# One change in a kernel of clustering and window attention: first image normalised by VectorE, idle transpositions behind waits, an argmax a superstep earlier, another order on ScalarE

## The chip, the cores and the metric

The kernel runs on the 8 cores of one Trainium2 chip. The batch of 32 images is split, 4 to a core, and the cores exchange nothing. The time is that of the slowest core, in microseconds (us). The engines of a core are TensorE (PE, its weight loads PEld), VectorE (DVE), ScalarE (ACT), GpSimd (POOL) and the queue of SyncE (SP), which issues most transfers. TensorE's clock has two levels, 1.2 and 2.4 GHz; the profile gives the granted clock as a share of the higher one.

## The reference, cut to what matters

`x` is (32, 192, 56, 56), all in f32. Two layers, each after a group normalisation (32 groups) and each added to its input.

```python
# layer 0: 8 heads of 32 channels, folds of 28x28, 4 centres (2x2 pooled) in each fold
xq, val = conv1x1(gn(x), W1, b1), conv1x1(gn(x), Wv, bv)      # split into heads and folds
cn, xn  = centres / |centres|, xq / |xq|
sim  = sigmoid(beta + alpha * cn . xn)                         # 4 centres x 784 pixels
mask = one_hot(argmax(sim, over the 4 centres));  sim *= mask
agg  = (sim . val + centre_values) / (mask.sum() + 1)
x    = x + conv1x1(sim^T . agg, W2, b2)
# layer 1: attention over a 7x7 window, 6 heads of 32 channels, with a bias table
q, k, v = conv1x1(gn(x), qkv);   attn = softmax(q . k(window) + bias)
x    = x + conv1x1(attn . v(window), proj)
```

## The kernel before, in words

Every engine runs the same list of supersteps `g`. An image's attention is 37 supersteps (`SS`), and the first layer of the next image is laid beside it, so one period is 37 supersteps; the first 37 (`g` below 0) have image 0's first layer alone, and the last period has attention alone.

Attention works on bands of 8 rows and on "duos", two units of (band, window column, head pair). A superstep `g` has two duos: TensorE makes their scores (`scores`, line 1156), VectorE adds the bias and takes maxima (`maxima`, line 738), ScalarE takes exponents (`exponents`, line 583) into `prob`, and in the next superstep VectorE divides by the row sums (lines 968 and 972). Two supersteps later TensorE turns them (`turn`, line 1167) and ScalarE copies them to `probT` (`copy_turned`, line 591), and three later TensorE multiplies with the values (`attend`, line 1133). TensorE's order in a superstep is scores, attend, turn, then side jobs.

Side jobs (`JOBS`, made by `cluster_jobs`, `attention_jobs`, `plan`) are filled by TensorE into two banks in turn, `psX[INDEX % 2]`, and emptied by the engine that `emptier` names: job n may only be filled when job n - 2 has been emptied. They are the second layer's products `qk` (part 0 queries of pairs 0 and 1, part 1 keys, part 2 both of pair 2; ScalarE into `qwin`, lines 630 and 636, VectorE into `kpad`, lines 807 and 812), `v` (into `vst`, line 645) and `proj` (line 817), and the first layer's jobs: `shift` and `mean` (group statistics, lines 1025 to 1035), `centres`, `spread`, `pixels` (weights for the cosines), 28 `feat` (ScalarE squares the features into `sq` and copies the cosines, lines 652 and 654) and 14 `tok` (transposed tokens into `xT`, line 861), then `sums` to `gout` and 16 `out0`.

The first layer, in order. VectorE sums pixels into `psums` as the four parts of the image land; `shift` makes a stand-in for the mean; ScalarE squares about it (`squares`, line 617, eight times); `mean` gives mean and variance; GpSimd raises to the power -1/2 (line 523); VectorE makes pooled centres, and GpSimd inverts their norms (line 549). GpSimd normalises the image chunk by chunk (`chunk`, 7 chunks, four instructions each, line 534). VectorE sums each token's squares (line 916). The norms are inverted by GpSimd (`inverse_norms`, line 543) for images 1 to 3; for image 0 by ScalarE's square root (line 714) and VectorE's reciprocal. The argmax runs in two parts (`PARTS`, chunks 0 to 3 and 4 to 6) of four stages: cosines, ScalarE's exponent (line 682), minima (four instructions, lines 779 to 785), firsts (788, 791), masks (794, 796). Their supersteps stand in a line of constants:

```python
COSINES, MINIMA, FIRSTS_OF, MASKS = (18, 23), (20, 24), (21, 25), (22, 25)
```

TensorE fills time with idle transpositions of the identity (line 1186), whose counts by superstep are in `WARM`; they wait for nothing and nobody reads them. ScalarE's order in a superstep is: both exponents of duo 0, copy of turned duo 0, attention output, the argmax exponent, the jobs that `early` picks by a table of costs (those within the first 20), copy of turned duo 1, both exponents of duo 1, the other jobs, then squares.

## Time and profile before

| what | value |
|---|---|
| median of 3 runs | 1033.7 us (1032.2 to 1034.35) |
| profiled execution, its own time | 1035.17 us |
| its span, slowest core (4) | 1033.4 us; the other cores 1017.7 to 1030.4 |
| PE, DVE, ACT, POOL busy, share of the span | 90%, 65%, 62%, 20% |
| mean granted clock, cores 0 to 7 | 0.975, 0.975, 0.983, 0.976, 0.972, 0.981, 0.980, 0.990 |
| start, until the first scores | 139.0 us |
| periods with images 0, 1, 2, 3 in attention | 236.6, 238.9, 239.0, 179.9 us |

All rows are from the slowest core, and times in them count from its first instruction. A busy time is one in which an instruction of the engine was under way; matmuls overlap, so TensorE's is not its peak. An idle time in brackets is that of the engine just before the instruction, with what ended it.

### The profile page before, as it was taken

The numbers are of one execution on the slowest core, as the hardware profiler recorded it, in microseconds if no ns is written. First come the engines' busy times: TensorE is split into PE (matmuls) and PEld (weight loads), VectorE is DVE, ScalarE is ACT, GpSimd is POOL, SyncE is SP. The second block draws the span as 40 slices with busy tenths as digits, with TensorE's granted clock in tenths as the row PEclk, the third lists the DMA queues.
The fourth block names the chain that finished last, engine by engine and source line by source line (L and its number), as shares of the span: only waits on it lengthen the run. The fifth ranks groups of instructions, "written<-read, shape, count | busy, mean of one in ns | idle before, by whom it ended". The sixth has DMA issues, their size and how long they took to land.

```text
span 1033.4 us, 28130 instructions; the slowest of 8 cores (1017.7 to 1033.4 us)
## 1 busy us (share of the span) xinstructions
PE 930.4 (90%) x10810; PEld 620.9 (60%) x10810; DVE 674.5 (65%) x2209; ACT 638.3 (62%) x2065; POOL 204.8 (20%) x183
## 2 busy tenths in 40 slices
PE   0788898999989999999989999999998999999987
PEld 0556555666666666666666566666666575666654
DVE  5346567645677768655577768755586767566673
ACT  3142349555566769565655768755655776777784
POOL 3330000265620000245730000226640000000000
PEclk9997999999999999899999999899999999999998
DMA  7130031202104042203015041222013031122230
GB/s 178 25 91 18 1 74 38 53 17 63 44 16 95 28 103 55 57 7 78 16 37 102 15 98 46 52 39 52 8 45 69 15 77 34 46 59 56 59 66 28
DMA packets 58861, 53.15 MB, mean 51 GB/s; under 512 B 10196, under 2 KB 55960, under 8 KB 58728
## 3 DMA queue, kind: packets, MB, share of 16 engines
q1 hardware_dynamic: 57380, 50.64, 21.3%
q8 instruction: 87, 1.43, 0.6%
q10 hardware_dynamic: 1348, 0.71, 0.4%
q14 instruction: 46, 0.38, 0.1%
HBM read 31.11 MB, written 20.28 MB: 50 GB/s over the span
## 4 chain that ended last, share of the span: by engine, by line
PE 70%; ACT 12%; DVE 11%; issue 5%; DMA 1%; SPq 0%; POOL 0%; ACTq 0%; DVEq 0%; POOLq 0%
PE bank L1167 11%; PE bank L1060 9%; PE bank L1156 9%; PE bank L1022 9%; PE bank L1008 8%; PE bank L1133 7%; PE bank L1016 6%; PE bank L1109 5%; ACT prob L583 4%; ACT probT L591 3%; DVE msc L738 2%; PE bank L1186 2%; DVE prob L972 2%; DVE nrm L916 1%; ACT sq L617 1%
## 5 line engine op out<-in xcount | busy, mean ns | idle before, releaser
L583 ACT ACTIVATE prob<-msc,nmx 128x196 f32<-128x196 f32 x588 | 263.4, 452 | 207.2 <-PE bank L1167 134.1
L738 DVE CUSTOM_DVE_ANT_0 msc<-bank,bmask 128x196 f32<-128x196 f32 x588 | 177.0, 357 | 92.2 <-PE bank L1156 90.6
L591 ACT ACTIVATE probT<-bank 112x512 f32<-112x512 f32 (+1 forms) x296 | 166.4, 578 | 2.3 <-PE bank L1167 1.8
L1167 PE MATMUL bank<-id_s,prob 128*112 128x128 f32 x1176 | 163.1, 283 | 0.0
L972 DVE TENSOR_TENSOR prob<-prob,rden 128x784 f32<-128x784 f32 x148 | 144.4, 976 | 5.1
L1008 PE MATMUL bank<-xband,qk_s 96*128 96x448 f32 x336 | 143.9, 558 | 0.4 <-DVE kpad L807 0.4
L1156 PE MATMUL bank<-kpad,qwin 32*64 32x196 f32 x2352 | 134.9, 340 | 3.8 <-DVE nmx L738 3.1
L1167 PEld LDWEIGHTS bank<-id_s,prob 128*112 128x112 f32 x1176 | 126.5, 135 | 14.0 <-issue 0.8
L1060 PE MATMUL bank<-wq,xtok 97*112 97x288 f32 x448 | 125.9, 418 | 8.2 <-DVE xT L861 3.7
L543 POOL TENSOR_TENSOR nrm<-nrm,nhalf 112x16 f32<-112x16 f32 x42 | 120.8, 2891 | 34.4 <-DVE nrm L916 34.4
L1133 PE MATMUL bank<-probT,vring 112*32 112x64 f32 (+1 forms) x4704 | 107.5, 225 | 19.6 <-ACT probT L591 18.7
L1156 PEld LDWEIGHTS bank<-kpad,qwin 32*64 32x64 f32 x2352 | 75.5, 131 | 77.4 <-issue 60.6
L1133 PEld LDWEIGHTS bank<-probT,vring 112*32 112x32 f32 (+1 forms) x4704 | 76.9, 111 | 70.5 <-issue 37.1
L583 ACT ACTIVATION_READ_ACCUMULATOR prob<-msc,nmx 128x1 f32 x588 | 112.5, 191 | 0.0
L1060 PEld LDWEIGHTS bank<-wq,xtok 97*112 97x112 f32 x448 | 75.2, 179 | 47.0 <-DVE xT L861 8.0
L652 ACT ACTIVATE sq<-bank 112x256 f32<-112x256 f32 x112 | 42.7, 381 | 89.6 <-PE bank L1060 88.7
L1022 PE MATMUL bank<-ochan,pt_s 128*128 128x448 f32 x224 | 96.4, 556 | 1.6 <-ACT ochan L611 1.0
L817 DVE SCALAR_TENSOR_TENSOR xbuf<-bank,cols,xbuf 96x448 f32<-96x448 f32 x56 | 37.8, 679 | 88.9 <-PE bank L1022 88.9
L534 POOL TENSOR_SCALAR xtok<-xbuf,rstd,nmr 97x224 f32<-97x224 f32 (+1 forms) x112 | 62.9, 574 | 162.2 <-DVE xT L861 144.1
L523 POOL TENSOR_TENSOR rstd<-veps,half 96x2 f32<-96x2 f32 x8 | 5.6, 695 | 421.9 <-DVE veps L829 421.9
L617 ACT ACTIVATE sq<-xbuf,nshift 96x784 f32<-96x784 f32 x64 | 60.6, 946 | 41.9 <-DVE nshift L837 25.6
L1008 PEld LDWEIGHTS bank<-xband,qk_s 96*128 96x128 f32 x336 | 60.7, 195 | 39.7 <-issue 37.9
(134 smaller groups left out, 1040.0 us busy)
## 6 DMA issues: line engine op xcount, KB each, us to landing
vring<-value_map SPq DMA_DIRECT2D x256, 73.5 KB
value_map<-vst SPq DMA_DIRECT2D x56, 168.0 KB
out<-xbuf SPq DMA_DIRECT2D x56, 168.0 KB, 2.3
xbuf<-in_x SPq DMA_DIRECT2D x12, 672.0 KB, 5.9
xbuf<-in_x SPq DMA_DIRECT2D x4, 336.0 KB, 7.7
mask_scratch<-in_table SPq DMA_DIRECT2D x48, 1.5 KB
wq<-in_w1t ACTq DMA_DIRECT2D x2, 192.0 KB
mask_scratch<-bmask SPq DMA_DIRECT2D x1, 294.0 KB
```

What stands on the lines that cost most here:

```text
L543: nc.gpsimd.tensor_tensor(q, q, nhalf[0:TOK, 0:1].broadcast_to([TOK, 16]), ALU.pow).then_inc(s_root.sem, 1)
L583: last = nc.scalar.activation(prob[:, n % PROBS, j, 0:NK], msc[:, n % SCORED, j, :], ACT.Exp, bias=nmx[:, n % SCORED, j:j + 1], scale=-1.0 ...
L591: nc.scalar.activation(probT[:, d % 2, 0:m], psT[d % 2][0:KA, 0:m], ACT.Copy).then_inc(s_trs.sem, 1)
L617: nc.scalar.activation(junk, xbuf[img % 2][0:HC, t, PIECE * k:PIECE * k + PIECE], ACT.Square, bias=nshift[:, t:t + 1], scale=1.0, accum_ou ...
L738: last = nc.vector.tensor_tensor_reduce(out=msc[:, n % SCORED, j, :], in0=psS[j][:, NK * (n % 2):NK * (n % 2) + NK], in1=bmask[:, pair, :] ...
L972: nc.vector.tensor_tensor(four, four, rden[:, :, None].broadcast_to([128, 4, NK]), ALU.mult).then_inc(s_norm.sem, 1)
L1008: last = mm(ps[:, 0:BAND], qk_s[:, t, 128 * k:128 * k + 128], xband[0:HC, (NBAND * img + b) % 2, t, :], start=(t == 0), stop=(t == 1))
L1022: last = mm(ps[:, 0:BAND], pt_s[:, e, HC * t:HC * t + 128], ochan[:, e, :], start=(e == 0), stop=(e == 1))
L1060: last = mm(ps[0:TOK, 0:D0 + HM], xtok[0:KP[t], c % 2, t, TOK * f:TOK * f + TOK], wq[0:KP[t], t, f // 2, HM * (f % 2):HM * (f % 2) + D0 + ...
L1133: last = mm(psO[0 if four else 1][q0:q0 + DH, 64 * c:64 * c + 64], vring[0:p, (STRIPS * img + ub + k) % VRING, c, v:v + DH], probT[0:p, d ...
L1156: last = mm(psS[j][64 * e:64 * e + 64, NK * (d % 2):NK * (d % 2) + NK], qwin[p0:p0 + DH, (NBAND * img + b) % 3, half, c, :], keys, start=T ...
L1167: last = mm_t(psT[d % 2][0:KA, 256 * j + 128 * k:256 * j + 128 * k + 128], prob[:, (STEPS * img + d) % PROBS, j, KA * k:KA * k + KA], id_s ...
```

## The change

- Image 0's chunks are normalised by VectorE: chunks 0 and 1 after the centre norms, chunk c + 2 after the second `tok` of chunk c. GpSimd inverts image 0's norms too; ScalarE's square roots and the two reciprocals go.
- A dummy square stands at ScalarE's start. The fill of `xbuf[1]`'s row of ones moves from superstep 1 to 12 of image 0, and TensorE waits for four rows instead of five; the fill of `kpad` is behind a signal of its own.
- Idle transpositions: `WARM` is 12, 4, 9, 12 instead of 12, 8, 20, 20, 16, 6, 12, 16; new ones are issued in `spread` and in `sums` of image 0, between waits for the steps of the chain that they accompany.
- The first part's minima, firsts and masks are each one superstep earlier.
- Mean 0 is the last job of its superstep instead of the first, and VectorE no longer takes it ahead of the division; it takes shift 0 ahead instead.
- ScalarE: the first job before the copy of turned duo 1, the second after it, the third between the two exponents of duo 1, the others behind.
- In the last band the queries of pairs 0 and 1 come before pair 2. In the last image VectorE empties the queries of bands 2 to 6.

Left out of the diff: declarations of signals and TensorE's wait for four rows (`s_rows`, as GpSimd's).

```diff
@@ -82,16 +82,13 @@
 MEAN0, CENTRE, CHUNKS, SUMS, OUT, MEAN1, HEAD = 7, 8, 11, 26, 28, 32, 33
-COSINES, MINIMA, FIRSTS_OF, MASKS = (18, 23), (20, 24), (21, 25), (22, 25)
+COSINES, MINIMA, FIRSTS_OF, MASKS = (18, 23), (19, 24), (20, 25), (21, 25)
...
 BANDS = {2: (1, 4), 3: (5, 9), 4: (10, 14), 5: (15, 20), 6: (21, 25)}
-WARM = {-SS + CHUNKS - 2: 12, -SS + CHUNKS - 1: 8, -SS + SUMS - 4: 20, -SS + SUMS - 3: 20, -SS + SUMS - 2: 16,
-        -SS + SUMS: 6, -SS + OUT - 1: 12, -SS + MEAN1: 16}
-COST = {"qk": 15, "v": 13, "proj": 15, "feat": 10, "tok": 6, "out0": 10, "sums": 30, "simT": 7}
@@ -102,7 +99,7 @@
...
     put(ADDED[0] + 1, 0, "shift", 0)
-    put(MEAN0, 0, "mean", 0)
+    put(MEAN0, 2, "mean", 0)
@@ -140,7 +137,9 @@
...
             continue
-        for n, job in enumerate((("qk", b, 1), ("qk", b, 2), ("qk", b, 0), ("v", b, 0), ("v", b, 1))):
+        pairs = (0, 2) if b == NBAND - 1 else (2, 0)
+        for n, job in enumerate((("qk", b, 1), ("qk", b, pairs[0]), ("qk", b, pairs[1]), ("v", b, 0), ("v", b, 1))):
@@ -176,22 +175,21 @@
...
     by = BY[job[0]]
+    if job[0] == "qk" and job[3] == 0 and job[1] == B - 1 and job[2] > 1:
+        return "dve"
     return by if isinstance(by, str) else by[job[3]]
+WARM = {-SS + MEAN0 - 2: 12, -SS + SUMS: 4, -SS + OUT - 1: 9, -SS + MEAN1: 12}
...
 EMPTIED = {job: sum(emptier(j) == emptier(job) for j in ORDERED[:n + 1]) for n, job in enumerate(ORDERED)}
-def early(g):
-    cost, out = 0, []
-    for job in JOBS[g]:
-        cost += COST.get(job[0], 8)
-        if cost <= 20:
-            out.append(job)
-    return out
+def for_scalar(g):
+    return [job for job in JOBS[g] if emptier(job) == "act" or (job[0] == "qk" and job[3] == 2)]
@@ -377,7 +375,7 @@
...
                     if CHUNKS + (6 * c + 2 * h + 1) * FEATS // (6 * TT) + 1 == step]
-        INITS = 9
+        INITS = 8
@@ -509,14 +507,16 @@
...
             nc.gpsimd.memset(pt_s[:, :, C:HC + 128], 0.0).then_inc(s_init.sem, 1)
-            nc.gpsimd.memset(kpad[:, :, :], 0.0).then_inc(s_init.sem, 1)
...
             pool.wait_ge(s_folds.sem, 5)
+            nc.gpsimd.memset(kpad[:, :, :], 0.0).then_inc(s_frames.sem, 1)
+            pool.wait_ge(s_frames.sem, 1)
             pool.wait_ge(s_init.sem, INITS)
-            pool.wait_ge(s_rows.sem, 5)
+            pool.wait_ge(s_rows.sem, 4)
@@ -544,17 +544,21 @@
...
                 inverse_std(img, 0)
-                chunk(img, 0)
+                if img == 1:
+                    pool.wait_ge(s_rows.sem, 5)
+                if img:
+                    chunk(img, 0)
...
                 nc.gpsimd.tensor_tensor(rcn[:, :], cn2[:, :], nhalf[0:16, 0:HEADS0], ALU.pow).then_inc(s_crt.sem, 1)
-                chunk(img, 1)
+                if img:
+                    chunk(img, 1)
                 for c in range(2, TT):
-                    chunk(img, c)
                     if img:
-                        inverse_norms(img, c - 2)
-                if img:
-                    inverse_norms(img, TT - 2)
-                    inverse_norms(img, TT - 1)
+                        chunk(img, c)
+                    inverse_norms(img, c - 2)
+                inverse_norms(img, TT - 2)
+                inverse_norms(img, TT - 1)
@@ -567,23 +571,28 @@
...
             act.wait_ge(s_init.sem, INITS)
+            nc.scalar.activation(sq[:, 0:1], ones[:, :], ACT.Square).then_inc(s_sq0.sem, 1)
+            act.wait_ge(s_sq0.sem, 1)
...
                 act.wait_ge(s_sbias.sem, 2)
-            def exponents(img, d):
+            def exponent(img, d, j):
+                if j >= len(DUOS[d]):
+                    return
...
                 n = STEPS * img + d
-                for j in range(len(DUOS[d])):
-                    last = nc.scalar.activation(prob[:, n % PROBS, j, 0:NK], msc[:, n % SCORED, j, :], ACT.Exp,
-                                                bias=nmx[:, n % SCORED, j:j + 1], scale=-1.0,
-                                                accum_out=den[:, n // 2 % 2, 2 * (n % 2) + j:2 * (n % 2) + j + 1])
-                last.then_inc(s_exp.sem, 1)
+                last = nc.scalar.activation(prob[:, n % PROBS, j, 0:NK], msc[:, n % SCORED, j, :], ACT.Exp,
+                                            bias=nmx[:, n % SCORED, j:j + 1], scale=-1.0,
+                                            accum_out=den[:, n // 2 % 2, 2 * (n % 2) + j:2 * (n % 2) + j + 1])
+                if j == len(DUOS[d]) - 1:
+                    last.then_inc(s_exp.sem, 1)
@@ -655,7 +664,7 @@
...
             for g in range(-SS, END):
-                first = early(g)
+                mine = for_scalar(g)
@@ -666,7 +675,8 @@
...
                 for img, d in now[0:1]:
-                    exponents(img, d)
+                    exponent(img, d, 0)
+                    exponent(img, d, 1)
@@ -680,16 +690,21 @@
...
                             nc.scalar.activation(some, some, ACT.Exp, bias=NBETA, scale=NA).then_inc(s_e.sem, 1)
-                for job in first:
-                    if emptier(job) == "act" or (job[0] == "qk" and job[3] == 2):
-                        empty(job)
+                for job in mine[0:1]:
+                    empty(job)
...
                     copy_turned(img, d)
+                for job in mine[1:2]:
+                    empty(job)
                 for img, d in now[1:2]:
-                    exponents(img, d)
-                for job in JOBS[g]:
-                    if job not in first and (emptier(job) == "act" or (job[0] == "qk" and job[3] == 2)):
-                        empty(job)
+                    exponent(img, d, 0)
+                for job in mine[2:3]:
+                    empty(job)
+                for img, d in now[1:2]:
+                    exponent(img, d, 1)
+                for job in mine[3:]:
+                    empty(job)
@@ -707,11 +722,7 @@
...
                             squares(own, 2 * PIECES + 2 * n, [(n // 2, 2 * (n % 2))])
-                    for part, (lo, hi) in enumerate(PARTS):
-                        if own == 0 and k == COSINES[part] - 1:
-                            act.wait_ge(s_nd.sem, 2 * hi)
-                            nc.scalar.activation(nrm[:, 32 * lo:32 * hi], nrm[:, 32 * lo:32 * hi], ACT.Sqrt).then_inc(s_norms.sem, 1)
@@ -729,6 +740,17 @@
...
                 last.then_inc(s_xband.sem, 1)
+            def chunk(c):
+                for t in range(2):
+                    for fh in range(2):
+                        src = rows(xbuf[0][0:KP[t], t, :])[:, FOLD * fh + TR * c:FOLD * fh + TR * c + TR, :]
+                        dst = xtok[0:KP[t], c % 2, t, 2 * TOK * fh:2 * TOK * fh + 2 * TOK]
+                        last = nc.vector.tensor_scalar(dst.rearrange("p (f r c) -> p f r c", f=2, r=TR),
+                                                       src.rearrange("p r (f c) -> p f r c", f=2),
+                                                       rstd[0:KP[t], 0, t:t + 1], nmr[0:KP[t], 0, t:t + 1], ALU.mult, ALU.add)
+                last.then_inc(s_xtok.sem, 1)
@@ -764,14 +786,7 @@
...
                 if stage == "cosines":
-                    if img:
-                        dve.wait_ge(s_root.sem, s_root.at(img - 1, 2 * hi))
-                    else:
-                        dve.wait_ge(s_norms.sem, part + 1)
-                        nc.vector.tensor_scalar(norms, norms, 1.0e-12, None, ALU.max).then_inc(s_inverse.sem, 1)
-                        dve.wait_ge(s_inverse.sem, 2 * part + 1)
-                        nc.vector.reciprocal(norms, norms).then_inc(s_inverse.sem, 1)
-                        dve.wait_ge(s_inverse.sem, 2 * part + 2)
+                    dve.wait_ge(s_root.sem, s_root.at(img, 2 * hi))
@@ -802,7 +817,11 @@
...
                     b = job[2]
-                    if job[3] == 1:
+                    if job[3] == 0:
+                        windows = ps[:, 0:BAND].rearrange("p (r n c) -> p n r c", n=NBAND, c=QB)
+                        dst = qwin[:, (NBAND * img + b) % 3, 0, :, :].rearrange("p n (r c) -> p n r c", c=QB)
+                        nc.vector.tensor_scalar(dst, windows, SCALE, SBIAS[0], ALU.mult, ALU.add).then_inc(done, 1)
+                    elif job[3] == 1:
@@ -860,6 +879,8 @@
...
                         .then_inc(done, 1)
+                    if img == 0 and h == 1 and c + 2 < TT:
+                        chunk(c + 2)
@@ -929,6 +950,9 @@
...
                         .then_inc(s_cn2.sem, 1)
+                    if img == 0:
+                        chunk(0)
+                        chunk(1)
@@ -946,6 +970,8 @@
...
             for g in range(-SS, END):
+                if g == -SS + HEAD:
+                    dve.wait_ge(s_frames.sem, 1)
@@ -956,9 +982,9 @@
...
                     maxima(img, d)
-                for job in JOBS[g]:
-                    if job[0] == "mean":
-                        empty(job)
+                urgent = [job for job in JOBS[g] if job[0] == "mean" and job[2] == 1 or job[0] == "shift" and job[2] == 0]
+                for job in urgent:
+                    empty(job)
@@ -974,11 +1000,11 @@
...
                 for job in JOBS[g]:
-                    if emptier(job) == "dve" and job[0] != "mean":
+                    if emptier(job) == "dve" and job not in urgent:
...
                     after_jobs(*lay)
-                if g == -SS + 1:
+                if g == -SS + CHUNKS + 1:
@@ -990,6 +1016,11 @@
...
             mm, mm_t = nc.tensor.matmul, nc.tensor.transpose
+            def warm(n):
+                for _ in range(n):
+                    mm_t(psS[0][:, 0:128], id_s[:, :], id_s[:, :])
@@ -1042,6 +1073,11 @@
...
                 elif kind == "spread":
+                    if img == 0:
+                        pe.wait_ge(s_csq.sem, 1)
+                        warm(4)
+                        pe.wait_ge(s_cn2.sem, 1)
+                        warm(8)
@@ -1067,6 +1103,15 @@
...
                     if img == 0:
+                        pe.wait_ge(s_nd.sem, 2 * TT)
+                        warm(8)
+                        pe.wait_ge(s_root.sem, 2 * TT)
+                        warm(5)
+                        pe.wait_ge(s_e.sem, 2)
+                        for step in range(8, 15):
+                            warm(5)
+                            pe.wait_ge(s_chain.sem, step)
+                        warm(3)
@@ -1181,9 +1226,7 @@
...
                 if g in WARM:
-                    for _ in range(WARM[g]):
-                        mm_t(psS[0][:, 0:128], id_s[:, :], id_s[:, :])
+                    warm(WARM[g])
```

## Rows read from the trace of the kernel before

**Rows 1.** Stretches: start, a middle period. Busy (count) per engine, PEclk, DMA, GB/s.
```profile
0.00:139.00 139.00, 93.56 (x519) 65.90 (x519) 66.41 (x151) 40.78 (x104) 27.59 (x48) 0.93 0.27 64
375.60:614.50 238.90, 225.75 (x2680) 150.17 (x2679) 165.30 (x549) 156.81 (x514) 59.06 (x45) 0.98 0.23 53
```

**Rows 2.** Order of time, the start. Start us, length us, instruction, idle before.
```profile
13.57 0.45 PE L1032 MATMUL bank<-psums,g_s 96*96 96x2 f32 x2 [13.57 <-DVE xbuf L982]
...
15.32 1.28 ACT L617 ACT_TABLE_LOAD   x1 [15.32 <-DVE nshift L834]
...
25.40 0.49 PE L1027 MATMUL bank<-ssq,g_s 96*96 96x8 f32 x2 [5.89 <-ACT sq L617]
...
32.37 1.63 POOL L549 TENSOR_TENSOR rcn<-cn,nhalf 16x8 f32<-16x8 f32 x1 [2.51 <-DVE cn L930]
...
34.88 2.82 PE L1186 MATMUL bank<-id_s 128*128 128x128 f32 x12
34.99 0.74 DVE L849 TENSOR_TENSOR cbd<-bank,cmask_s 128x16 f32<-128x16 f32 x8 [0.55 <-PE bank L1047]
...
40.18 2.11 PE L1060 MATMUL bank<-wq,xtok 97*112 97x288 f32 x8
```

**Rows 3.** Tiles `id_s` and `xbuf`, 0 to 30 us. ns min/median/max, starts.
```profile
L563 ACTq DMA_DIRECT2D id_s<-in_ident x1: 449/449/449, 1.2 to 1.2; - x1
...
DMA to landing us min/median/max: 9.3/9.3/9.3
...
L408 SPq DMA_DIRECT2D xbuf<-in_x x4: 387/447/1049, 0.7 to 2.2; - x4
...
DMA to landing us min/median/max: 7.3/11.5/14.6
```

**Rows 4.** Lines 543 and 727, whole execution. ns min/median/max, starts.
```profile
L543 POOL TENSOR_TENSOR nrm<-nrm,nhalf x42: 2887/2890/2896, 215.7 to 770.0; 112x16 f32<-112x16 f32 x42
...
L727 DVE TENSOR_SCALAR xband<-xbuf,rstd,nmr x56: 416/503/515, 126.7 to 955.8; 97x448 f32<-97x448 f32 x28, 96x448 f32<-96x448 f32 x28
```

**Rows 5.** Order of time, the first argmax's end.
```profile
86.52 0.28 ACT L714 ACTIVATE nrm<-nrm 112x96 f32<-112x96 f32 x1 [1.84 <-DVE nrm L916]
...
89.35 0.71 ACT L682 ACTIVATE cosv<-cosv,derived 112x384 f32<-112x384 f32 x1 [1.25 <-DVE cosv L776]
...
94.85 0.65 PE L1074 MATMUL bank<-pooledT,fsel_s 16*128 16x193 f32 x1 [4.75 <-issue]
```

**Rows 6.** Stretches around the first sums, columns as in rows 1.
```profile
83.80:94.50 10.70, 6.30 (x59) 6.06 (x56) 9.33 (x18) 3.33 (x6) 0.00 (x0) 1.00 0.00 0
94.50:104.70 10.20, 9.76 (x130) 7.07 (x131) 2.49 (x8) 0.00 (x0) 0.00 (x0) 0.50 0.01 2
```

**Rows 7.** TensorE's waits, 375.6 to 614.5 us: total, times, longest.
```profile
PE bank L1133 <- ACT probT L591: 3.0, 4, 1.3
PE bank L1066 <- ACT vst L645: 1.7, 2, 1.2
PE bank L1027 <- ACT sq L617: 1.3, 1, 1.3
...
PE bank L1066 <- ACT qwin L630: 0.8, 1, 0.8
```

**Rows 8.** Order of time, end of superstep 19 to 21, image 1.
```profile
510.29 0.56 DVE L861 COPY xT<-bank 112x386 f32<-112x386 f32 x1 [1.66 <-PE bank L1067]
...
518.54 0.67 DVE L779 TENSOR_REDUCE nrm<-cosv 112x128 f32<-112x512 f32 x1
...
520.23 0.95 DVE L785 RECIPROCAL nrm<-nrm 112x128 f32<-112x128 f32 x1
```

**Rows 9.** Stretches of supersteps 7 and 24, columns as in rows 1.
```profile
410.90:415.30 4.40, 2.79 (x59) 2.12 (x58) 3.67 (x13) 4.33 (x13) 0.00 (x0) 1.00 0.47 112
415.30:422.20 6.90, 6.76 (x57) 3.76 (x58) 3.14 (x17) 3.45 (x12) 0.69 (x1) 0.51 0.07 18
538.20:541.60 3.40, 3.40 (x14) 3.35 (x15) 1.15 (x2) 2.45 (x8) 0.00 (x0) 0.50 0.01 2
```

8 lines of the change are left out of this document (4 added, 4 removed).

## The prediction

> **What bounds the kernel now.** I read the views in this order: busy time by stage, then the granted TensorE clock, then who waited for whom inside one period of 37 supersteps, then the order of time at the few places that the diff touches. The stages are the start (0 to 139 us, image 0's first layer, no attention yet), three periods of some 239 us in which attention of one image runs beside the first layer of the next, and a last period of 180 us with attention alone. In a middle period TensorE is busy 225.75 of 238.90 us [rows 1]: it sets the pace, and all that can be won there without removing matmuls is its 13.15 us of idle time and what a low clock costs. In the start it is busy 93.56 of 139.00 us, at a mean clock of 0.93, so 45 us are open: here a chain of small steps sets the end, and the change mostly works on it.
>
> **The start, up to the first feature matmul.** Before, TensorE's first product (the "shift") starts at 13.57 us; it waited for VectorE's fill of a row of the second image buffer [rows 2]. The change moves that fill (line 982) to a later superstep and lowers the wait to four rows. What is late next is the identity matrix, which was issued at 1.20 and took 9.3 us to land, so 10.5 us [rows 3]. The shift and its copy then end near 11.2. ScalarE's eight squares follow. Before, a table load of 1.28 us began at 15.32 and ended at 16.60, and the product that needs the last square ran at 25.40 [rows 2], so the eight squares take 8.8 us. The load now hangs on a dummy square made while ScalarE has nothing else: 11.2 + 8.8 = 20.0 us. The four parts of image 0 don't undo this: the last was issued at 2.2 and the slowest took 14.6, so by 16.8 us [rows 3], before the seventh square (11.2 + 6.6 = 17.8) reads it. Gain 25.4 - 20.0 = 5.4; I take 5.2, for the shift now also goes ahead of the second part's sums on VectorE.
>
> The rest of this stretch: VectorE now normalises chunks 0 and 1 (eight instructions of 224 elements) between the centre norms and the step that waits for GpSimd's power of 1.63 us [rows 2]. That shape isn't in the trace on VectorE. Nearest is line 727, 448 elements in 503 ns, so half of it, 0.25, as the low bound, and 0.50 as the high one (no cheaper for being shorter) [rows 4]. At 0.25 it is 2.0 us against 1.63 and the handshake: 0.3 us late; at 0.50, 2.3 us late. I take 0.25, because such instructions are limited by elements at this size. Against that, the twelve idle transpositions at 34.88, which took 2.82 us [rows 2], stood in front of the "pixels" products; VectorE's eight small products, which "pixels" needs, began at 34.99 and were done at 35.73 [rows 2]. They are now four and eight, put in front of the wait instead of behind it, and the eight after "pixels" are gone. That gives 2.0 us. Net 1.7. The first feature product comes at 40.18 - 5.2 - 1.7 = 33.3.
>
> **From there to the sums.** This took 94.85 - 40.18 = 54.7 us [rows 2, 5]. Square roots and their reciprocals go, and with them ScalarE's switches of tables: four loads as the one at 15.32 stand at lines 714 and 682, two of them in TensorE's way, so -2.6. In their place GpSimd raises fourteen slices to the power -1/2 at 2.89 us each, as it did for the other images [rows 4]: 40.5 us in all, about the length of the seven chunks, so it just keeps up. At the end: before, 94.85 - 86.52 = 8.3 us from the start of the root to the sums; now 2.9 + 0.6 for the product + 5.5 from the exponent on (89.35 to 94.85) [rows 5] = 9.0, +0.7. And the first part's minima, now a superstep earlier, fall between chunk 5's copies: +2.7, worked out below. Net +0.8, so sums at 33.3 + 54.7 + 0.8 = 88.8.
>
> **After the sums** 34 idle transpositions become 25; at 2.82/12 = 0.235 us cold, nine are 2.1 us, and about half of them stood on the path: -1.0. The start is shorter by 5.2 + 1.7 - 0.8 + 1.0 = 7.1 us.
>
> **The clock and the idle transpositions.** Between 83.8 and 94.5 us TensorE ran 59 products in 6.30 us, 56 of them idle transpositions, and then nothing; the clock was 1.00 throughout, the level of 2.4 GHz; then it fell to 0.50 (1.2 GHz) for 10.2 us, over the sums [rows 6]. So transpositions hold the clock here. The new ones are woven between the steps of the argmax, some 40 of them: at full clock 4.3 us within 9 us of chain, hidden; if the clock is low 40 x 0.21 = 8.4 us, still within it, but the part after the exponent (38, 7.8 us) isn't covered by 5.5: 2.3 us late. I take neither gain nor loss: the sums were cold before too.
> The Trainium skill (TensorE: Matmul & The Clock Gate, Part 4: PE-mode transpose) says that the full clock doesn't engage for transposes, which don't count as work in the same way. By that rule they would be useless here and stand in the way. Rows 6 speak against it.
>
> **The periods, each of images 0 to 2.** TensorE's waits in one of them stand in [rows 7].
> - The mean of image n+1 (step 7) goes behind the query product. TensorE waited 1.3 us there for ScalarE's last square; the product, which lasts about as long, covers that. Behind it, ScalarE now empties the query bank before copying the second turned probabilities, so TensorE's next attention products wait; such waits are 0.75 each now (3.0 in 4), and I take 0.6. Net -0.7. VectorE no longer takes the mean first; what waits for it is GpSimd's power and the centres in step 8, with a superstep to spare.
> - ScalarE empties a bank before the second copy and between exponents. The waits for `vst` (1.7) and `qwin` (0.8) end: -2.5. Exponents come up to 4 us later in crowded steps; the division that needs them is a superstep later on VectorE, which hides it. With the cover gone it would be the first rival.
> - Steps 22 to 24: the last band's query products change places and the masks (1.4 us on VectorE) move to step 21, so the maxima of step 23 are no longer behind them. Of the 3.0 us for `probT` I give half: -1.5.
> - The minima of the first part move from the end of step 20 to the end of step 19. There VectorE is free only at 510.29 + 0.56 = 510.85, when the scores of step 20 are ready. The chain of four takes 518.54 to 521.18 = 2.65 us [rows 8]. Behind it queue the maxima, the division, two sums and the token copy whose bank TensorE's next feature product needs. Before, the chain filled time in which VectorE had nothing. +2.7.
> Sum -2.0 per period, -6.0 for three.
> - The clock. While TensorE was busy 2.79 of 4.40 us (410.9 to 415.3) the clock was full; then it was 0.51 for 6.9 us [rows 9]. This comes once per period; without the wait for the mean I expect it not to come in two periods of three. It costs between 0 and half of 6.9; half of that half, 1.7, for work of others then sets the pace. With 0.75 of the falls gone: 3 x 1.3 = 3.9. After step 24's waits it falls for 3.4 us more [rows 9], at most 1.7 each; one of three gone: 1.7.
>
> **Last period.** VectorE takes five query banks of 0.6 us each from ScalarE. TensorE waits there for `probT`, in steps without any bank: 0.
>
> **Sum.** 7.1 + 6.0 + 3.9 + 1.7 = 18.7 us. The profiled execution took 1035.17 us (span 1033.4 and 1.8 around it), 1.5 above the median of 1033.7. 1035.2 - 18.7 = 1016.5 in its own terms, and 1033.7 - 18.7 = 1015.0 against the median: 1015.
>
> **Rivals.**
> A. The chain in step 20 hides, and the clock never falls in the periods: 8 us more, 1007. For it: TensorE gets ahead elsewhere. Against: VectorE is in order and the token copy is behind the chain.
> B. Only the start gains. What TensorE saves at the banks comes back as waits for `probT`, which is behind the emptying now: 1033.7 - 7.1 = 1027.
> C. The gated transpositions don't hold the clock and stand in the way: 2.3 us at the argmax, 2 to 3 at the first chunk, run at the low clock: 1020.
> D. Slower, by one mechanism: the second copy of turned probabilities waits on ScalarE for a bank that TensorE fills last, and TensorE's next attention products wait for the copy. Those waits are 0.75 us each now, in four supersteps of a period [rows 7]. Some 14 supersteps of a period (11 to 21 and 33 to 35) get the new order in full, 42 in three; with one such wait in each it is 31.5 us, less the 18.7: 1046. It decides from 18.7 / 42 = 0.45 us each. For it: the last bank is filled as the superstep ends. Against: the scores and the first half of the attention products run ahead of the need.
>
> **Chances.** Forecast 0.50, A 0.20, B 0.10, C 0.10, D 0.07, and 0.03 for a clock that falls oftener and makes it slower. A measurement of this kernel can't tell 0.2% (2 us) from no change. Faster 0.88 (all but D, the 0.03 and a little of B), same 0.04, slower 0.08. The forecast's own range is 1008 to 1022; with A at its low end and B at the high one it is 1004 to 1027.
>
> **What would show it.** The shift at 10.5, the mean's second product near 20, features at 33, sums at 89, first scores at 132. In step 7 no wait at the mean; none for `vst` and `qwin`; a wait of 3 us for `xT` in step 20; fewer falls of the clock at step 7. It is wrong if waits for `probT` grow in the crowded steps, or if the clock falls at step 20 instead.

## The result and the profile after

The changed kernel takes 1022.36 us (median of 4 runs, 1022.06 to 1023.5), the kernel before 1032.95 in the same comparison. The ratio is 0.9898, interval 0.9881 to 0.9915: faster by 10.6 us, where 18.7 were forecast. The time lies in the range of the prediction (1004 to 1027), 7.4 us above its point. In the medians of the experiments an execution in the chip's slower state (cores of one die or of both at a lower clock, and the time longer) is left out, where the expectations count one in: they have 1002.9 for e1 and 1008.3 for e8, the text 1002.7 and 1007.3.

The profiled execution took 1022.38 us; its slowest core is core 2 with a span of 1020.6 (1033.4 before, in an execution 2.2 us above its median: so the spans differ by more than the medians). Its parts beside those of before:

| part | before | after | difference | forecast |
|---|---|---|---|---|
| start, up to the mean's second product | 25.40 | 20.42 | -5.0 | -5.2 |
| from there to the first feature product | 14.78 | 14.35 | -0.4 | -1.7 |
| from there to the sums | 54.67 | 62.34 | +7.7 | +0.8 |
| from the sums to the first scores | 44.2 | 42.7 | -1.5 | -1.0 |
| three periods | 714.4 | 703.2 | -11.2 | -11.6 |
| last period | 179.9 | 177.6 | -2.3 | 0 |
| span | 1033.4 | 1020.6 | -12.8 | -18.7 |

The periods came out at the forecast sum; the start, from which 7.1 us were to come, gave nothing (139.0 to 139.8, and 137.0 in the mean of the eight cores before and after). The sum of the periods is right only because errors of both signs cancel, as the supersteps show (image 1, us before and after): step 7 8.16 and 4.83, steps 11 to 18 together 65.5 and 63.5, step 20 9.65 and 13.41, step 23 5.14 and 4.50, step 24 8.47 and 6.11, step 3 5.60 and 6.53.

First the stretches of the kernel after, with the columns of [rows 1]: the start, a middle period, a stretch behind the wait in step 20, and two parts of the stretch in which TensorE ran only idle transpositions.

```profile
0.00:139.80 139.80, 99.06 (x513) 68.06 (x513) 72.58 (x175) 35.44 (x99) 54.53 (x34) 0.91 0.28 64
372.70:607.50 234.80, 221.57 (x2676) 147.92 (x2675) 165.47 (x549) 157.60 (x514) 59.26 (x45) 0.99 0.24 54
...
510.60:514.00 3.40, 3.40 (x6) 1.62 (x5) 0.17 (x1) 0.91 (x4) 3.40 (x2) 0.50 0.37 96
...
90.30:94.20 3.90, 3.89 (x18) 3.49 (x19) 2.98 (x6) 0.89 (x3) 0.00 (x0) 0.50 0.00 0
94.20:97.10 2.90, 2.90 (x27) 2.75 (x25) 1.77 (x4) 0.00 (x0) 0.00 (x0) 1.00 0.00 0
```

TensorE's idle time in the period is 13.2 us, as much as in [rows 1]; what fell is its busy time, from 225.75 to 221.57 for the same instructions, which is time at the low clock. The waits of that period (total, times, longest), which answer to [rows 7], show how the idle time was exchanged:

```profile
PE bank L1178 <- ACT probT L600: 3.6, 7, 0.9
PE bank L1096 <- DVE xT L880: 2.9, 1, 2.9
...
PE bank L1102 <- ACT vst L654: 0.3, 1, 0.3
```

The mean's 1.3 us are gone, `vst` fell from 1.7 to 0.3, and a wait of 2.9 for `xT` is new. It is this one, in the order of time of step 20, which answers to [rows 8]:

```profile
502.55 0.56 DVE L880 COPY xT<-bank 112x386 f32<-112x386 f32 x1 [1.66 <-PE bank L1103]
503.02 0.68 DVE L794 TENSOR_REDUCE nrm<-cosv 112x128 f32<-112x512 f32 x1
...
504.72 0.95 DVE L800 RECIPROCAL nrm<-nrm 112x128 f32<-112x128 f32 x1
505.59 0.30 DVE L760 CUSTOM_DVE_ANT_0 msc<-bank,bmask 128x196 f32<-128x196 f32 x1
...
507.76 1.27 DVE L937 TENSOR_REDUCE nrm<-sq 112x16 f32<-112x512 f32 x2
508.95 0.55 DVE L880 COPY xT<-bank 112x386 f32<-112x386 f32 x1
509.55 1.26 PE L1096 MATMUL bank<-wq,xtok 97*112 97x288 f32 x4 [2.94 <-DVE xT L880]
```

The chain of four (L794 to L800) stands ahead of the maxima, the sums of squares and the token copy, and TensorE stands still for 2.94 us until that copy frees its bank. One microsecond later the granted clock is 0.50 for 3.4 us, the stretch 510.6 to 514.0 above. In the kernel before, the low clock came at step 7 [rows 9]; it has moved to step 20.

The start, which answers to [rows 2]:

```profile
7.79 1.28 ACT L574 ACT_TABLE_LOAD   x1 [7.79 <-issue]
...
10.88 0.48 PE L1063 MATMUL bank<-psums,g_s 96*96 96x2 f32 x2 [10.88 <-DMA id_s<-in_ident]
...
20.42 0.49 PE L1058 MATMUL bank<-ssq,g_s 96*96 96x8 f32 x2 [0.15 <-ACT sq L626]
...
27.08 2.54 DVE L749 TENSOR_SCALAR xtok<-xbuf,rstd,nmr 97x224 f32<-97x224 f32 x8
27.23 3.40 POOL L553 TENSOR_TENSOR rcn<-cn,nhalf 16x8 f32<-16x8 f32 x1 [4.79 <-DVE cn L951]
...
32.44 1.53 PE L1088 MATMUL bank<-cbd,w1n_s 128*97 128x64 f32 x8 [0.92 <-DVE cbd L868]
...
34.77 6.48 PE L1096 MATMUL bank<-wq,xtok 97*112 97x288 f32 x16 [0.80 <-DVE wq L876]
```

Two things are to be seen. GpSimd's power of the centre norms took 3.40 us beside VectorE's chunks, 1.63 without them [rows 2]. And the first chunk's sixteen feature products took 6.48 us: the first of them start 0.48 us apart, and from 39.6 us on, where the first record of a full clock stands, 0.24 apart. Before, the idle transpositions had already brought the clock up at 39.9, just ahead of the features at 40.18. (A stretch ahead of the first record is printed with a clock of 1.00; there the spacing of the products is what to read.)

### The profile page after: what moved, and what is told of

It reads as the page before. It is cut to its first block, busy times and chain, and to the rows that moved or that the text cites. A ratio compares the mean times of both kernels' runs of the same rounds, so it can differ in the third digit from the quotient of the medians.

```text
span 1020.6 us, 28400 instructions; the slowest of 8 cores (1014.1 to 1020.6 us)
## 1 busy us (share of the span) xinstructions
PE 924.3 (91%) x10800; PEld 617.6 (61%) x10800; DVE 684.3 (67%) x2238; ACT 632.6 (62%) x2055; POOL 232.3 (23%) x169
## 4 chain that ended last, share of the span: by engine, by line
PE 68%; DVE 14%; ACT 11%; issue 5%; DMA 1%; POOL 1%; ACTq 0%; DVEq 0%; POOLq 0%
PE bank L1212 12%; PE bank L1096 10%; PE bank L1053 9%; PE bank L1201 8%; PE bank L1039 7%; PE bank L1178 7%; PE bank L1047 6%; PE bank L1154 5%; ACT probT L600 3%; ACT prob L591 3%; DVE msc L760 2%; DVE prob L998 2%; DVE nrm L937 1%; DVE kpad L831 1%; ACT sq L626 1%
## 5 line engine op out<-in xcount | busy, mean ns | idle before, releaser
L543 POOL TENSOR_TENSOR nrm<-nrm,nhalf 112x16 f32<-112x16 f32 x56 | 161.3, 2900 | 66.0 <-DVE nrm L937 66.0
L1212 PE MATMUL bank<-id_s,prob 128*112 128x128 f32 x1176 | 160.7, 280 | 0.0
L1096 PE MATMUL bank<-wq,xtok 97*112 97x288 f32 x448 | 132.1, 435 | 17.5 <-DVE xT L880 14.0
L1039 PE MATMUL bank<-xband,qk_s 96*128 96x448 f32 x336 | 139.3, 543 | 0.4 <-DVE kpad L826 0.4
L1212 PEld LDWEIGHTS bank<-id_s,prob 128*112 128x112 f32 x1176 | 124.4, 134 | 13.8 <-issue 0.5
L1096 PEld LDWEIGHTS bank<-wq,xtok 97*112 97x112 f32 x448 | 79.3, 188 | 58.6 <-DVE xT L880 18.5
L1053 PE MATMUL bank<-ochan,pt_s 128*128 128x448 f32 x224 | 99.0, 569 | 1.5 <-ACT ochan L620 1.0
L1047 PE MATMUL bank<-vt_s,xband 97*112 97x192 f32 x448 | 83.5, 332 | 1.3 <-DVE xband L738 1.3
```

Of the source, the lines that this page charges most:

```text
L543: nc.gpsimd.tensor_tensor(q, q, nhalf[0:TOK, 0:1].broadcast_to([TOK, 16]), ALU.pow).then_inc(s_root.sem, 1)
L1039: last = mm(ps[:, 0:BAND], qk_s[:, t, 128 * k:128 * k + 128], xband[0:HC, (NBAND * img + b) % 2, t, :], start=(t == 0), stop=(t == 1))
L1047: last = mm(ps[0:TOK, o:o + C], xband[0:KP[t], (NBAND * img + b) % 2, t, q:q + TOK], vt_s[0:KP[t], t, :], start=(t == 0), stop=(t == 1))
L1053: last = mm(ps[:, 0:BAND], pt_s[:, e, HC * t:HC * t + 128], ochan[:, e, :], start=(e == 0), stop=(e == 1))
L1096: last = mm(ps[0:TOK, 0:D0 + HM], xtok[0:KP[t], c % 2, t, TOK * f:TOK * f + TOK], wq[0:KP[t], t, f // 2, HM * (f % 2):HM * (f % 2) + D0 + ...
L1212: last = mm_t(psT[d % 2][0:KA, 256 * j + 128 * k:256 * j + 128 * k + 128], prob[:, (STEPS * img + d) % PROBS, j, KA * k:KA * k + KA], id_s ...
```

## The experiments

e1, e2, e3, e4 and e9 change one thing in the changed kernel. Since e1 won almost 20 us, the others change one thing in e1.

**e1: the argmax back.**

```diff
-COSINES, MINIMA, FIRSTS_OF, MASKS = (18, 23), (19, 24), (20, 25), (21, 25)
+COSINES, MINIMA, FIRSTS_OF, MASKS = (18, 23), (20, 24), (21, 25), (22, 25)
```

> The changed kernel (1022.4 us) with the first part's minima, firsts and masks back in supersteps 20, 21 and 22. Theory: the chain in front of step 20's maxima is what makes step 20 last 13.4 us instead of 9.65 and stalls TensorE 2.9 us between chunks 5 and 6 of image 0. Then step 20 is back at 9.7 in three periods (-11), the start is some 3 us shorter, and steps 22 to 24 give back up to 1 us each period with the masks: 1011 us (1008 to 1015). Rival: the time is spent on VectorE anyway, and the masks in step 22 bring back the waits for probT of steps 23 and 24 (8.5 us in step 24 instead of 6.1): 1019 to 1024.

Measured 1002.72 us (0.9713, 0.9697 to 0.973): 19.6 us less than with the move, where I expected 11. Step 20 is 9.65 us again, steps 23 and 24 stay at 4.50 and 6.17. The wait is 0.83 as before, and no low clock is left in the periods of images 1 and 2 (busy 219.81 for the same instructions):

```profile
362.20:593.20 231.00, 219.81 (x2676) 147.14 (x2675) 165.24 (x549) 157.64 (x514) 59.53 (x45) 1.00 0.22 54
```

```profile
496.28 0.55 DVE L880 COPY xT<-bank 112x386 f32<-112x386 f32 x1
496.88 1.23 PE L1096 MATMUL bank<-wq,xtok 97*112 97x288 f32 x4 [0.83 <-DVE xT L880]
...
500.25 0.67 DVE L794 TENSOR_REDUCE nrm<-cosv 112x128 f32<-112x512 f32 x1
```

Of the 3.76 us of step 20, 2.11 are the wait and 1.65 the low clock. In three periods that is 12.3 us (14.42 against 9.65 in the third, where the fall is longer), the last period is 1.2 shorter, and 6.8 lie in the start (139.8 against 133.0): 3.0 from the features to the sums, where the same chain stood between chunk 5's copies and TensorE waited 2.94 us before the product at 77.46; 2.6 behind the sums, where the clock had fallen at 124.9 (on four of the eight cores, and on none of e1); and 1.2 ahead of the features, which is a difference of cores (core 2 there, core 5 here).

**e9: only the minima back.**

```diff
-... = (18, 23), (19, 24), (20, 25), (21, 25)
+... = (18, 23), (20, 24), (20, 25), (21, 25)
```

> The changed kernel (1022.4 us) with only the minima back in superstep 20; the firsts (20) and masks (21) stay a superstep earlier than before. Theory: the whole cost of the argmax move, 19.4 us, is the chain of four that stands ahead of step 20's maxima and token copy; the firsts and masks stand where VectorE has nothing to do. Then this one is within 2 us of e1_argmax_back (1002.9), step 20 at 9.65 us, and step 21 at most 0.7 longer: 1001 to 1005 us. Rival: the queue behind the firsts costs as well; with minima and firsts both at the end of step 20, the copies and the normalised band behind them come up to 1.4 us later in three periods and at the start: 1006 to 1012 us.

Measured 1007.11 (0.9748, 0.9727 to 0.977), 4.4 above e1: the rival. Step 20 is 9.65, but step 21 takes 7.59 us instead of 6.24 in each of three periods, 4.05 us. The firsts and a band's normalisation now stand between the chain and the next maxima, which start only at 506.85, when their scores had been made by 504.19:

```profile
503.29 0.90 PE L1201 MATMUL bank<-kpad,qwin 32*64 32x196 f32 x16
...
505.41 0.69 DVE L806 TENSOR_REDUCE most<-equal 112x128 f32<-112x512 f32 x1
...
506.01 0.92 DVE L738 TENSOR_SCALAR xband<-xbuf,rstd,nmr 97x448 f32<-97x448 f32 x2
506.85 0.35 DVE L760 CUSTOM_DVE_ANT_0 msc<-bank,bmask 128x196 f32<-128x196 f32 x1
...
509.42 0.30 PE L1102 MATMUL bank<-id_s,xtok 97*112 97x97 f32 x1 [0.60 <-ACT cosv L663]
```

Behind step 20 there was room for the chain alone.

**e4: ScalarE's order of before**, in the changed kernel.

```diff
-                for job in mine[0:1]:
+                for job in mine:
                     empty(job)
                 for img, d in turned[1:2]:
                     copy_turned(img, d)
-                for job in mine[1:2]:
-                    empty(job)
                 for img, d in now[1:2]:
                     exponent(img, d, 0)
-                for job in mine[2:3]:
-                    empty(job)
-                for img, d in now[1:2]:
                     exponent(img, d, 1)
-                for job in mine[3:]:
+                for job in rest:
                     empty(job)
```

> The changed kernel with ScalarE's order of before (jobs picked by cost, copy of duo 1, both exponents, other jobs). Theory: the new order is worth the waits for vst and qwin, 2.5 us in a period, and some of steps 23 and 24: 7 to 10 us slower, 1030 to 1032. Rival: the shorter steps 7, 18, 23 and 24 come from the mean and the swapped query products, and the order is worth less than 1 us a period: 1022 to 1025.

Here `mine` is what `early` picks, and `rest` the others.

Measured 1030.51 (10 runs; 0.9988, 0.9963 to 1.0013), 8.1 above the changed kernel. The waits for `vst` (1.7) and `qwin` (0.8) are back (period of image 1):

```profile
PE bank L1111 <- ACT vst L667: 1.7, 2, 1.2
...
PE bank L1111 <- ACT qwin L652: 0.8, 1, 0.8
```

Step 18 takes 0.85 us more than with the new order, eight others (4, 6, 11 to 14, 16, 17) 0.16 to 0.32 more each, step 3 takes 0.92 less: there the new order costs a wait for `probT`. That is 1.8 us in a period and 5.5 in three. The rest lies in the period with image 2 in attention: there the clock falls once more, outside step 20, on four of e4's cores and on none of the changed kernel's. On the slowest it is at step 8, for 10.2 us, and the period takes 241.4 us against 235.5.

**e5: the mean first**, in e1.

```diff
-    put(MEAN0, 2, "mean", 0)
+    put(MEAN0, 0, "mean", 0)
-                urgent = [job for job in JOBS[g] if job[0] == "mean" and job[2] == 1 or job[0] == "shift" and job[2] == 0]
+                urgent = [job for job in JOBS[g] if job[0] == "mean"]
```

> e1_argmax_back (1002.9 us) with both halves of the mean's product first in their superstep and emptied first by VectorE, as in the kernel before. Theory (the mean's place is worth time): in the kernel before TensorE waited 1.3 us for the mean's operand in each period and a low-clock stretch of 6.8 us began right behind it; with the mean last neither is left, and step 7 went from 8.16 to 4.83 us and step 8 from 6.35 to 6.33. Put back, the wait returns and, where the fall of the clock returns too, 3.3 us per period: 1007 to 1013 us, step 7 at about 8 us. Rival (the falls moved for another reason, such as ScalarE's order, and the mean's place only shifts work inside the step): at most 1.3 us per period, step 7 and step 8 together as in e1, 1003 to 1006 us. For image 0 the mean alone is worth at most 5 us of the start by my prediction; by the rival below 1 us, as squares and transfers set it there.

The last line also takes shift 0 out of its place ahead of the division, so for image 0 the edit undoes more than the mean. Measured 1011.09 (0.9801, 0.9784 to 0.9819), 8.4 above e1. Core 1, the slowest, has the wait and the low clock of before together, step 7 at 8.16 us for image 1:

```profile
407.05 0.49 PE L1058 MATMUL bank<-ssq,g_s 96*96 96x8 f32 x2 [1.34 <-ACT sq L626]
```

```profile
403.00:407.00 4.00, 2.29 (x54) 1.66 (x46) 3.36 (x12) 3.93 (x12) 0.00 (x0) 1.00 0.61 134
407.00:413.80 6.80, 6.75 (x57) 3.75 (x58) 3.14 (x17) 3.35 (x11) 0.69 (x1) 0.50 0.01 2
```

The clock doesn't fall on every core and in every period: on core 0 the first two periods take 230.1 and 232.8 us, on core 1 231.6 and 234.4. Against the slowest core of e1, core 1 takes 2.2 us more in the start (135.2, its mean's product at 21.3 against 19.2) and 2.4, 3.3 and 0.7 more in the three periods, 6.4 together. The eight cores run the same program, and the slowest counts.

**e6: the last band's queries unswapped**, in e1.

```diff
-        pairs = (0, 2) if b == NBAND - 1 else (2, 0)
+        pairs = (2, 0)
```

> e1_argmax_back (1002.9 us) with the last band's two query products in the order of before. Steps 23 and 24 became shorter by 0.64 and 2.34 us per period in the changed kernel and stayed so with the argmax and with ScalarE's order put back. Theory (the swapped query products did it): both return to 5.1 and 8.4 us, 3 us in each of three periods, 1009 to 1012 us. Rival (another part did it, such as the mean's place or the clock's history): steps 23 and 24 stay at 4.5 and 6.2 us and the time within 1.5 us of e1's.

Measured 1009.81 (0.9783, 0.9765 to 0.98), 7.1 above e1. Steps 23 and 24 are 5.14 and 8.46 us again (6.80 in the period where the clock didn't fall). In the order of time, step 23 and 24 of image 1, the wait of 1.33 us:

```profile
515.56 1.39 DVE L831 TENSOR_SCALAR kpad<-bank,cols 64x448 f32<-64x448 f32 x2
...
517.71 0.69 DVE L811 TENSOR_TENSOR cosv<-xtok,nrm 112x512 f32<-112x512 f32 x1
...
518.43 0.36 DVE L760 CUSTOM_DVE_ANT_0 msc<-bank,bmask 128x196 f32<-128x196 f32 x1
...
519.12 0.46 ACT L591 ACTIVATE prob<-msc,nmx 128x196 f32<-128x196 f32 x1 [1.64 <-DVE nmx L760]
...
521.24 0.63 ACT L645 ACTIVATE qwin<-bank,derived 128x448 f32<-128x448 f32 x1
521.77 0.59 ACT L600 ACTIVATE probT<-bank 112x512 f32<-112x512 f32 x1
...
522.41 0.43 PE L1178 MATMUL bank<-probT,vring 112*32 112x64 f32 x16 [1.33 <-ACT probT L600]
```

In e1 the exponent's wait is 0.35 and this one 0.72. A bank of pair 2 costs VectorE two instructions (1.40 us) for the keys; in step 23 these, with the masks, stand ahead of the maxima, the exponents start late, and everything behind them on ScalarE too. The swap takes them out of step 23. The masks' place made no difference, as e1 showed.

**e7: GpSimd normalises image 0**, in e1: its chunks, ScalarE's roots and VectorE's reciprocals as before.

```diff
-                if img:
-                    chunk(img, 0)
+                chunk(img, 0)
...
-                    dve.wait_ge(s_root.sem, s_root.at(img, 2 * hi))
+                    if img:
+                        dve.wait_ge(s_root.sem, s_root.at(img - 1, 2 * hi))
+                    else:
+                        dve.wait_ge(s_norms.sem, part + 1)
...
+                        nc.vector.reciprocal(norms, norms).then_inc(s_inverse.sem, 1)
```

> e1_argmax_back (1002.9 us) with image 0's chunks normalised by GpSimd and its norms by ScalarE's root and VectorE's reciprocal, as in the kernel before; the gated idle transpositions stay. Theory: in the changed kernel VectorE's eight chunk instructions took 2.5 us ahead of the centres' spread and GpSimd's power of the centres' norms took 3.4 us instead of 1.63, which eats what the move saves ahead of the first feature; behind it the move saves one table load of 1.3 us and the reciprocal, but GpSimd's powers follow the last chunk. So the move is worth little: 1001 to 1006 us, the first feature earlier by 1 to 2 us, the sums later by 0 to 3. Rival (the move is what shortens the start): 1007 to 1010 us.

Measured 1003.62 (0.9727, 0.9709 to 0.9744), 0.9 above e1, within what can't be told apart. The first feature product comes at 31.9 to 33.4 us (32.5 to 34.4 in e1), the first scores at 130.5 to 134.9 (130.0 to 133.0). In the mean of the cores e7 has the features 0.9 us earlier and the sums 0.7 earlier than e1, and loses it behind the sums, where the clock falls on seven of its eight cores (42.5 us to the first scores against 40.1). The part of the change that is named first buys about nothing.

**e2: VectorE's chunks 0 and 1 ahead of the centres**, in the changed kernel.

```diff
                     last.then_inc(s_pooled.sem, 1)
+                    if img == 0:
+                        chunk(0)
+                        chunk(1)
```

> The changed kernel with VectorE's chunks 0 and 1 of image 0 issued right after the pooled centres, while TensorE makes the centres, and no longer beside GpSimd's power of the centre norms. Theory: that power took 3.40 us instead of 1.63 because VectorE's eight instructions ran beside it; it is back at 1.6, and the first feature product comes 1.8 us earlier (33.0 instead of 34.8 on the slowest core): 1020.5 us. Rival: the power is slow for another reason (its first call without a chunk before it) and stays at 3.4, features at 34.8, no change in time: 1022.4.

Measured 1020.81 (0.989, 0.9875 to 0.9905), 1.55 less, as expected. The eight instructions take the same 2.53 us; what they stood beside has changed, and GpSimd's power is as short as before:

```profile
26.86 1.63 POOL L553 TENSOR_TENSOR rcn<-cn,nhalf 16x8 f32<-16x8 f32 x1 [4.79 <-DVE cn L954]
```

**e3, e8 and e12: the idle transpositions.** e3 is the changed kernel and e8 is e1, both with the old table and no gated ones; e12 is e1 without the gated ones ahead of the sums (the second part of the diff alone).

```diff
-WARM = {-SS + MEAN0 - 2: 12, -SS + SUMS: 4, -SS + OUT - 1: 9, -SS + MEAN1: 12}
+WARM = {-SS + CHUNKS - 2: 12, -SS + CHUNKS - 1: 8, -SS + SUMS - 4: 20, -SS + SUMS - 3: 20, -SS + SUMS - 2: 16,
+        -SS + SUMS: 6, -SS + OUT - 1: 12, -SS + MEAN1: 16}
...
                 elif kind == "sums":
                     if img == 0:
-                        pe.wait_ge(s_nd.sem, 2 * TT)
-                        warm(8)
...
-                        warm(3)
```

> The changed kernel with the idle transpositions of before: the old table, none behind waits. Theory: the gated ones buy nothing; features start 2 us later but at the full clock (first chunk 4.1 us instead of 6.5), the sums don't wait 1 us for late transpositions, but are made at the low clock as before: 1020 to 1024. Rival: the gated ones hold the clock over the sums; without them the low clock comes back over sums to gout, 3 to 5 us: 1026.

> e1_argmax_back (1002.9 us) with the old table of idle transpositions and none of the gated ones. With the argmax moved this made no difference (1021.4 against 1022.4 us). Theory: the gated ones buy nothing, since the old ones hold the clock as well in most of the argmax: 1001.5 to 1004.5 us. Rival: with the argmax back they hold the clock through the sums (2.5 us at full clock against 4.7 before): 1005 to 1008 us, low clock in the start longer by 4 us or more on most cores.

> e1_argmax_back (1002.9 us) without the 56 gated idle transpositions ahead of the sums; the twelve gated ones at the spread and the short table stay. With the whole old table this kernel took 1008.3 us. Theory: about 2 us of those 5.4 are the twelve old transpositions in front of the first feature, the rest is the low clock at the sums and later: the clock falls before the sums and they take 4.7 us instead of 2.5: 1005 to 1008 us. Rival: the gated ones at the argmax buy nothing, the 5.4 us all come from the first feature and from where the clock's falls land in the last period: 1002 to 1004 us.

Measured 1021.38 for e3 (0.9897, 0.9881 to 0.9913; 1.0 less than the changed kernel), 1007.26 for e8 (0.9761, 0.9738 to 0.9784; 4.5 above e1, its runs from 1005.5 to 1009.4) and 1009.77 for e12 (0.9775, 0.9752 to 0.9797; 7.1 above e1). The edit of e12 takes out 51 transpositions, not the 56 of its expectation. With the argmax back the gated ones are worth something: my expectation of e8 missed, and that of e12 had the right side but 1.8 us too little. From the first product of the sums to the first scores e1 takes 40.1 us on every core, e12 42.7 to 48.8. The difference is time at the low clock, which lasts until 88.0 to 90.8 us on the eight cores of e1, until 95.8 to 107.7 in e12. Core 4 of e12 and core 5 of e1:

```profile
91.80:107.70 15.90, 15.20 (x149) 11.64 (x149) 3.74 (x9) 0.00 (x0) 0.00 (x0) 0.50 0.01 1
```

```profile
93.40:133.00 39.60, 33.32 (x245) 20.72 (x245) 17.86 (x56) 10.93 (x21) 0.69 (x1) 1.00 0.09 23
```

Why they were worth nothing with the argmax forward is settled in part. In the mean of the cores, new table and gated ones together bring the features 1.5 us earlier (2.4 with the argmax back), lengthen the way to the sums by 3.0 (4.1) and shorten the way behind them by 2.0 (3.5): the changed kernel lacks 1.5 us there, as the clock falls again behind the sums on four of its cores and on none of e1. What brings on that fall isn't settled.

**e10 and e11: a better version.** Both are e1 with e2's edit and with step 2's side jobs on ScalarE behind its copies and exponents. e10 has eight more idle transpositions ahead of the first features.

```diff
+                if g % SS == 2:
+                    mine = [None, None, None] + mine
...
-WARM = {-SS + MEAN0 - 2: 12, ...
+WARM = {-SS + MEAN0 - 2: 12, -SS + CENTRE + 1: 4, -SS + CENTRE + 2: 4, ...
```

> e1_argmax_back (1002.9 us) with three edits: VectorE normalises image 0's chunks 0 and 1 ahead of the centres instead of between them and the spread (alone worth 1.6 us in the changed kernel), ScalarE's banks of step 2 emptied after its copies and exponents (step 3 went from 5.60 to 6.53 us with the new order), and eight more idle transpositions before the spread. Expected: 1.6 + 3 x 0.9 and up to 3 us from the clock at the first chunks, 996 to 999.5 us; a rival says that the clock falls elsewhere instead and that step 3's wait only moves to step 4: 1000 to 1003 us.

> e10_best without the eight more idle transpositions. Theory: the clock at the first chunks is low for up to 24 us where TensorE has little to do before the spread, and eight transpositions hold it; without them 998 to 1001 us, 1 to 3 us over e10. Rival: they make no difference.

Measured 1000.63 for e10 (0.968, 0.9656 to 0.9705; 997.2 to 1002.7) and 1002.84 for e11 (0.9717, 0.9692 to 0.9742): e10 falls on its rival's side, and e11 is above what I expected. e10 is the fastest kernel of all, 32.0 us under the one before, but its gain over e1 (2.1 us) is less than its runs differ by. The eight transpositions (e10 against e11) are worth 2.2 us by the medians; in the profiled runs they bring the first scores 3.9 us earlier in the mean of the cores (127.2 and 131.1). In e10's profiled run the first chunk is what it should be, and the first scores come at 126.4 to 128.7 us:

```profile
31.75 0.61 PE L1029 MATMUL bank<-id_s 128*128 128x128 f32 x4
32.71 4.12 PE L1102 MATMUL bank<-wq,xtok 97*112 97x288 f32 x16 [0.35 <-DVE wq L882]
```

Step 3 is 5.60 us again, but of the 0.93 won there steps 4, 6 and 8 give back 0.6 (image 1).

**The bookkeeping.** From before to e1 it is 29.9 us (1032.6 and 1002.7). Taken back one at a time: the mean 8.4, ScalarE's order 8.1, the queries 7.1, the idle transpositions 4.5, image 0 on VectorE 0.9, together 29.0. That this comes so near to the whole is partly chance. ScalarE's order was taken back in the changed kernel and not in e1, and no run takes back what starts the shift earlier (the fill of the row of ones, the dummy square; the mean's product comes 5.0 us earlier in the changed kernel) or VectorE's query banks in the last image. The argmax takes 19.6 of it away again.

## Why the prediction was right or wrong

**The mean's product** at 20.0: measured 20.42, and 10.88 for the shift's 10.5, started by the identity's transfer. Right, for the reasons given.

**The first feature product** at 33.3: measured 34.77. Two steps failed. "At 0.25 it is 2.0 us against 1.63": VectorE's eight instructions took 2.54 us, 0.32 each: not limited by their elements alone, as I had reasoned when I took 0.25. And GpSimd's power didn't stay at 1.63 but took 3.40 beside them (e2: 1.63 again). And the twenty idle transpositions that I counted as 2.0 us of obstacle were what had the clock up for the first chunk. With the old table (e8, its slowest core) the features start later, at 36.81, but the sixteen take 4.06 us, and the first chunk ends as early as in e1: in both, the first transposed tokens come at 40.5 to 40.7. e10 has both. In e8:

```profile
36.81 4.06 PE L1092 MATMUL bank<-wq,xtok 97*112 97x288 f32 x16
```

**Features to sums** +0.8: measured +7.7, the largest miss. Of it 3.0 are the minima, by e1 (sized right at 2.7; another 2.6 were lost behind the sums, where the clock fell); 2.4 are the first chunk, 6.48 us for the 4.06 it takes at the full clock; 1.0 are the gated transpositions, which ended that much after the masks. The other 1.3 stay open; the clock was also low from 49.8 to 53.2. What I set against it didn't come: the table loads and the end of the chain were to give 1.9 (2.6 less 0.7), but in the mean of the cores this stretch takes 58.4 us with roots and table loads (e7) and 58.2 without (e1). So the failed steps are the gain from the roots and the one above, that the idle transpositions were only in the way. GpSimd's powers kept up, as forecast: with the old table (e8) it is 54.0 to 55.7 us from the features to the first product of `xT`, on the eight cores, and 55.6 on the slowest core of before.

**The minima in step 20**, +2.7 per period: measured +3.76 (2.11 of wait, 1.65 of clock), 12.3 us in three periods for my 8.1. The queue behind the chain was named rightly. What I had only as a way to be wrong ("or if the clock falls at step 20 instead") was the case.

**The mean in the periods**, -0.7 and -1.3 of clock: measured -3.33 per period between the traces of the two slowest cores, 10.0 in three. e5 shows less: of its 8.4 us 2.2 lie in the start and 6.4 in the three periods. The mechanism is right. The size is right by e5, where the clock falls for 3.4 us, for 6.8 and not at all, and too small beside core 4 of before, where it fell for 6.8 us in every period. In the changed kernel it falls at step 7 on no core, where I left a quarter of the falls (the text has one in three, the sum a quarter) and gave each 1.7; it cost 2.0 (3.33 less the wait of 1.34).

**ScalarE's order**, -2.5 per period, 7.5 in all: 8.1 by e4. The sum is right in part by luck: step for step the order is worth 1.8 per period, 5.5 in all, since step 3 loses 0.93, a term that I missed; the rest is a fall of the clock in e4's third period.

**Steps 22 to 24**, -1.5 per period and 1.7 for the clock, 6.2 in all: measured 9.0 in the trace, 7.1 by e6. Sized too small, and the cause was half wrong: all of it is the swap, none of it the masks' place (e1).

**The last period**, 0: -2.3 between the slowest cores, but that is core 4's own: the clock was low there for 7.0 us. The seven other cores of before took 176.9 to 177.1, those of the changed kernel take 176.4 to 178.9, so 0 was right.

**The rivals.** B, only the start gains, was the opposite of what happened. D didn't come: waits for `probT` went from 3.0 us to 3.6 in a period, where D needed six more to decide. A was half right: once the argmax is back (e1), the clock falls in neither the second nor the third period. C came in one of its two prices: the first chunk ran at the low clock and took 2.4 us more, and without the new transpositions the changed kernel is 1.0 faster (e3). Its ground, that the gated ones don't hold the clock, is refuted. In the kernel after, TensorE ran nothing but them from 90.22 to 97.11, and the granted clock rose from 0.50 to 1.00 at 94.2 in their midst (18 of them in 3.9 us, then 27 in 2.9, in the first fence above); in e12, without them, it was 0.50 on core 4 until 107.7. There are 51 of them, not some 40, and they made the sums 1.0 us late, not 2.3 (1.8 on the slowest core of e1, where more of them ran at the low clock). The Trainium skill (TensorE: Matmul & The Clock Gate, Part 4: PE-mode transpose) holds that the full clock doesn't engage for transposes. These traces don't agree: the granted clock rose to 1.00 over transpositions alone.

## What to carry to other kernels

A long chain may move forward only to a place where its engine is free before the next work that the path needs; count what is queued behind it, and then count the clock as well: here a stall of 1.3 to 2.9 us on a nearly saturated TensorE was followed by 3.4 to 6.8 us at half the clock, which cost about as much as the stall itself. Before idle transpositions are taken off the path, look at how fast the next real products would start without them. Test a bundle of edits one by one: here one of six cost two thirds of what the others won. And compare more cores than the slowest: what only one of them shows, as the 2.3 us of the last period, isn't the change's.

## What the runs showed of the hardware

- GpSimd's power over 16x8 elements took 3.40 us beside eight VectorE instructions of 224 elements (3.10 on one core of e1), and 1.63 in each run without them beside it (before, e2, e7, e10, e11). VectorE's eight took 2.5 us either way.
- VectorE's instructions of 224 elements took 0.38 us each by their own length and 0.32 in a row of eight, those of 448 0.50 [rows 4] and 0.46 in a row of two (e9): more than half in both.
- A square on ScalarE of one element per partition, made while it waited, took the table load of 1.28 us off the path, to 7.79 us.
- The falls of the clock repeat: at the same superstep on most cores, in the periods for 3.4 or 6.8 us (once 10.2, in e4), in the start for up to 27.3 (two cores of e12). Which cores and periods are spared differed from run to run, and the time of the slowest core with it; by what rule isn't settled here.
